# Transposing DMA transfers in place of TensorE transposes in a post-norm attention layer, and a semaphore clear in four parts

**Trace summary.** One profiled execution on the slowest core, in us unless ns is written; L12 is line 12 of the kernel. 1 busy time (PEld: TensorE's weight loads), 2 busy tenths in 40 slices (PEclk: granted clock), 3 DMA queues, 4 the chain that ended last, 5 costly groups with the idle time before them and its releaser, 6 DMA issues.

```text
span 322.2 us, 5942 instructions; the slowest of 8 cores (321.0 to 322.2 us)
## 1 busy us (share of the span) xinstructions
PE 308.6 (96%) x2024; PEld 147.9 (46%) x2024; DVE 185.8 (58%) x367; ACT 138.6 (43%) x240; POOL 58.3 (18%) x57
## 2 busy tenths in 40 slices
PE   6899999999999999999999999998999999989991
PEld 2344444445444454544444455544444554544541
DVE  0033529714899956684033655769346569858555
ACT  1022400014668475544333276445225656404674
POOL 7900000500062448025300000220320000000000
PEclk9999999999999999999999999999999999999998
DMA  4999999999996902964200001422500010220015
GB/s 27 157 146 135 142 177 163 183 168 237 220 170 119 249 3 75 142 205 167 67 2 0 0 2 54 144 65 77 187 2 0 2 49 19 102 95 1 3 65 195
DMA packets 9532, 32.37 MB, mean 100 GB/s; under 512 B 1184, under 2 KB 1184, under 8 KB 9120
## 3 DMA queue, kind: packets, MB, share of 16 engines
q0 software_dynamic: 5040, 16.78, 32.4%
q1 hardware_dynamic: 4320, 14.96, 14.4%
q10 hardware_dynamic: 144, 0.26, 0.2%
HBM read 38.29 MB, written 8.39 MB: 145 GB/s over the span
## 4 chain that ended last, share of the span: by engine, by line
PE 83%; DMA 5%; issue 3%; DVE 3%; ACT 3%; POOL 1%; DVEq 0%; ACTq 0%; POOLq 0%
PE pb L417 17%; PE pb L301 17%; PE pb L457 15%; PE pb L334 9%; PE pb L218 9%; PE pb L209 6%; DMA x_fm<-xt 5%; PE pb L291 4%; PE pb L430 2%; PE pb L394 2%; PE pb L357 1%; ACT sq_out L617 1%; PE pb L373 1%; DVE ssum L821 1%; POOL wv_sb L1116 1%
## 5 line engine op out<-in xcount | busy, mean ns | idle before, releaser
L1100 POOL TENSOR_TENSOR xr<-xr,bo_rows 128x1024 f32<-128x1024 f32 x16 | 38.9, 2444 | 119.1 <-DMA xr<-x 89.3
L417 PE MATMUL pb<-wo_sb,ao_sb 128*128 128x512 bf16 x256 | 56.9, 379 | 1.2 <-DVE ao_sb L847 1.2
L457 PE MATMUL pb<-swt_sb,rc_fm 128*128 128x512 bf16 x248 | 55.5, 379 | 0.0
L545 ACT ACTIVATE k_fm<-pb,bcol_sb 128x512 bf16<-128x512 f32 x28 | 18.9, 686 | 56.8 <-PE pb L291 32.9
L301 PE MATMUL pb<-x_fm,wk_sb 128*128 128x512 bf16 x192 | 43.1, 379 | 0.0
L417 PEld LDWEIGHTS pb<-wo_sb,ao_sb 128*128 128x128 bf16 x256 | 24.5, 98 | 29.6 <-issue 1.6
L457 PEld LDWEIGHTS pb<-swt_sb,rc_fm 128*128 128x128 bf16 x248 | 23.8, 98 | 26.4
L602 ACT ACTIVATE sq_out<-xr,negmean 128x1024 bf16<-128x1024 f32 x16 | 18.4, 1148 | 33.3 <-DVE rc_tm L873 33.3
L884 DVE SCALAR_TENSOR_TENSOR xr<-pb,negmean,xr 128x512 f32<-128x512 f32 x30 | 22.2, 750 | 14.9 <-PE pb L457 14.9
L847 DVE SCALAR_TENSOR_TENSOR ao_sb<-pb,bcol_sb 128x512 bf16<-128x512 f32 x32 | 19.8, 682 | 18.9 <-PE pb L394 18.9
L209 PE MATMUL pb<-wv_sb,x_fm 128*128 128x512 bf16 x128 | 28.4, 379 | 1.8 <-DMA wv_sb<-wv 1.2
(11 more groups left out here) (78 smaller groups left out, 312.0 us busy)
## 6 DMA issues: line engine op xcount, KB each, us to landing
y<-xr SPq DMA_DIRECT2D x15, 512.0 KB, 3.3
xr<-x SPq DMA_DIRECT2D x12, 512.0 KB, 4.6
x_fm<-xt POOLq DMA_DIRECT2D x8, 256.0 KB, 20.3
wv_sb<-wv POOLq DMA_DIRECT2D x8, 256.0 KB, 18.7
wq_sb<-wq POOLq DMA_DIRECT2D x4, 512.0 KB, 29.4
wk_sb<-wk POOLq DMA_DIRECT2D x4, 512.0 KB, 45.6
wo_sb<-wo POOLq DMA_DIRECT2D x1, 2048.0 KB, 63.4
xr<-x POOLq DMA_DIRECT2D x4, 512.0 KB, 26.3
```

The costliest lines, as they stand in the source:

```text
L417: mm = e.matmul(pb[j % 4][:, :], ao[:, s * D + kk * 128: s * D + (kk + 1) * 128], wo[:, kk * D + hf * 512: kk * D + (hf + 1) * 512], start ...
L457: mm = e.matmul(pb[j % 4][:, :], rcf[:, s * D + kk * 128: s * D + (kk + 1) * 128], swt[:, kk * D + hf * 512: kk * D + (hf + 1) * 512], sta ...
L545: e.activation(dst[:, j * GTOK:(j + 1) * GTOK], pb[j if g == 0 else j % 4][:, :], AF.Identity, bias=bcol[:, b0 + j:b0 + j + 1], scale=1.0) ...
L1100: e.tensor_tensor(xr[:, sl * D:(sl + 1) * D], xr[:, sl * D:(sl + 1) * D], bob[:, :], ALU.add).then_inc(s_xb, 1)
```

**Timings so far.**

| | before |
|---|---|
| time, median of 3 runs | 323.42 us (323.39 to 323.57) |
| the profiled execution: time | 323.78 us |
| the profiled execution: span of the slowest core | 322.2 us (cores 321.0 to 322.2) |
| PE busy | 308.6 us (96%), 2024 matmuls |
| DVE busy | 185.8 us (58%) |
| ACT busy | 138.6 us (43%) |
| POOL busy | 58.3 us (18%) |

**Reference program.**

```python
# src (8, 2048, 1024) float32; H = 8 heads, dk = 128, blocks of bs = 64 tokens
q = (src @ Wq + bq).reshape(B, nb, bs, H, dk)      # k and v likewise
scores = jnp.einsum('bnqhd,bnkhd->bhnqk', q, k) * dk ** (-0.5)
probs = jax.nn.softmax(scores, axis=-1)            # 64 keys of the own block
out = jnp.einsum('bhnqk,bnkhd->bnqhd', probs, v).reshape(B, S, D)
x = _layernorm(src + out @ Wo + bo)
x = _layernorm(x + jnp.einsum('bsi,oi->bso', x, jnp.sign(weight)))
```

**Patch.** The centred rows of every tile, and the probabilities of groups 1 to 3, are transposed by DMA transfers (`dma_start` with `transpose=True`) from SBUF to SBUF, all issued by SyncE; the TensorE transposes and the copies out of PSUM for them are gone. Group 0's probabilities are still transposed by TensorE. The feed-forward product and the attention output wait for the transfers' semaphores. SyncE's order is new: the transfers of group 0's centred rows come before the loads of the rows of tiles 4 to 7; stores, probability transfers, loads and the next group's row transfers follow in turn. GpSimd's additions of bo and its last load of transposed x wait for other points of the program. In the last group all of V but its fourth tile comes before the attention output of tiles 0 and 1, and the fourth tile after it. VectorE does the second residual of the last group's second tile before the first tile's output. The semaphores are cleared in four parts, by GpSimd, SyncE, ScalarE and VectorE.

```diff
...
+        s_prT = [sem(f"probsT_in{i}") for i in range(4)]
+        s_rcT = [sem(f"rcT_in{i}") for i in range(4)]
...
         s_ps, s_pt, s_pao = sem("pe_scores"), sem("pe_probsT"), sem("pe_ao")
-        s_po, s_pr, s_pf = sem("pe_oproj"), sem("pe_rcT"), sem("pe_ffn")
+        s_po, s_pf = sem("pe_oproj"), sem("pe_ffn")
         s_av, s_aq, s_ak = sem("act_v"), sem("act_q"), sem("act_k")
-        s_exp, s_art = sem("act_exp"), sem("act_rcT")
+        s_exp = sem("act_exp")
         s_sq1, s_sq2 = sem("act_sq1"), sem("act_sq2")
...
                         got_k(e, g, 7)
-                    e.wait_ge(s_art, 4 * (g - 1) + s + 1)
                 for h in range(H):
...
-            def probs_transpose(g, s):
-                t = 4 * g + s
-                if t == 0:
+            def probs_transpose0(s):
+                if s == 0:
                     e.wait_ge(s_ident, 2)
...
-                    e.wait_ge(s_sub, 4 * g + 2 + s // 2 + 1)
-                e.wait_ge(s_prb, t + 1)
+                    e.wait_ge(s_sub, 2 + s // 2 + 1)
+                e.wait_ge(s_prb, s + 1)
                 bank = pb[6 + s // 2].bitcast(BF16)
...
                 t = 4 * g + s
-                e.wait_ge(s_dpt, t // 2 + 1)
+                if g == 0:
+                    e.wait_ge(s_dpt, 1 if s == 0 else 2)
+                else:
+                    e.wait_ge(s_prT[s], 16 * g)
                 for j in (2 * s, 2 * s + 1):
                     got_v(e, g, j)
-                if s == 1:
-                    e.wait_ge(s_dpt, 2 * g + 2)
-                elif s > 1:
+                if s < 2:
+                    e.wait_ge(s_sub, 4 * g + 2 * s + 2)
+                else:
...
-            def rc_transpose(g, s):
-                e.wait_ge(s_rc, 4 * g + s + 1)
-                e.wait_ge(s_dao, 2 * (4 * g + (2 if s < 2 else 3)) + 2)
-                bank = pb[4 + s].bitcast(BF16)
-                for c in range(NCH):
-                    mm = e.transpose(
-                        bank[:, c * 128:(c + 1) * 128],
-                        rcb[:, s * D + c * 128: s * D + (c + 1) * 128],
-                        ident[:, :])
-                mm.then_inc(s_pr, 1)
...
                     e.wait_ge(s_sign, NCH)
-                e.wait_ge(s_art, t + 1)
+                e.wait_ge(s_rcT[s], 16 * (g + 1))
                 for hf in range(2):
...
                         scores(g, s)
-                elif g == NG - 1:
-                    v(g, 0)
-                    v(g, 1)
                 if g == 0:
                     k(1, 0, 2)
-                    probs_transpose(g, 0)
-                    probs_transpose(g, 1)
+                    probs_transpose0(0)
+                    probs_transpose0(1)
                     k(1, 2, 4)
-                    probs_transpose(g, 2)
-                    probs_transpose(g, 3)
+                    probs_transpose0(2)
+                    probs_transpose0(3)
                     k(1, 4, 6)
...
                     q(g + 1, 0, 8)
-                    probs_transpose(g, 0)
-                    probs_transpose(g, 1)
-                    k(g + 1, 0, 2)
-                    probs_transpose(g, 2)
-                    probs_transpose(g, 3)
-                    k(g + 1, 2, 4)
+                    k(g + 1, 0, 4)
                     attnout(g, 0)
...
-                    probs_transpose(g, 0)
-                    probs_transpose(g, 1)
-                    v(g, 2)
-                    probs_transpose(g, 2)
-                    probs_transpose(g, 3)
-                    v(g, 3)
+                    for s in range(3):
+                        v(g, s)
                     attnout(g, 0)
                     attnout(g, 1)
+                    v(g, 3)
                     oproj(g, 0)
...
                 oproj(g, 2)
-                rc_transpose(g, 0)
                 oproj(g, 3)
-                rc_transpose(g, 1)
                 for s in range(4):
...
                         scores(g + 1, s)
-                    if s < 2:
-                        rc_transpose(g, s + 2)
...
-            def rc_out(t):
-                s = t % 4
-                e.wait_ge(s_pr, t + 1)
-                e.copy(rcf[:, s * D:(s + 1) * D],
-                       pb[4 + s].bitcast(BF16)[:, :]).then_inc(s_art, 1)
...
                 t = 4 * g
-                var1(t)
-                var1(t + 1)
-                rc_out(t)
-                var1(t + 2)
-                rc_out(t + 1)
-                var1(t + 3)
-                rc_out(t + 2)
+                for s in range(4):
+                    var1(t + s)
                 istd2(t)
...
                     exp(t + 4)
-                rc_out(t + 3)
                 istd2(t + 1)
...
-            def probs_out(t):
-                s = t % 4
-                e.wait_ge(s_pt, t + 2)
+            def probs_out0(s):
+                e.wait_ge(s_pt, s + 2)
                 e.tensor_copy(prT[:, s * 512:(s + 2) * 512],
...
                 if g == 0:
-                    probs_out(t)
-                    probs_out(t + 2)
+                    probs_out0(0)
+                    probs_out0(2)
                     for j in range(3):
...
                 elif g < NG - 1:
-                    probs_out(t)
-                    probs_out(t + 2)
                     for s in range(4):
...
                 else:
-                    probs_out(t + 2)
                     ao_out(t)
...
                     sm_norm(t + 7)
-                    probs_out(t + 4)
                     out(t + 2)
...
                     resid2(t)
+                    resid2(t + 1)
                     out(t)
-                    resid2(t + 1)
                     resid2(t + 2)
...
-            e.wait_ge(s_wf[NCH // 2 - 1], 16)
-            e.wait_ge(s_dq1, 8)
-            for t in range(4, NX):
-                load_x(t)
-            for t in range(NT - 1):
+            def probs_transpose(t):
+                s = t % 4
+                e.wait_ge(s_prb, t + 1)
+                e.dma_start(
+                    bass.AP(prT, s * 512, [[4 * 512, 128], [128, 4], [1, 128]]),
+                    prb[:, s * 512:(s + 1) * 512].rearrange(
+                        "p (c f) -> p c f", c=4),
+                    transpose=True).then_inc(s_prT[s], 16)
+            def rc_transpose(t):
+                s = t % 4
+                e.wait_ge(s_rc, t + 1)
+                e.dma_start(
+                    bass.AP(rcf, s * D, [[4 * D, 128], [128, 8], [1, 128]]),
+                    rcb[:, s * D:(s + 1) * D].rearrange(
+                        "p (c f) -> p c f", c=8),
+                    transpose=True).then_inc(s_rcT[s], 16)
+            def store(t):
                 sl = t % NX
...
                             xr[:, sl * D:(sl + 1) * D]).then_inc(s_y[sl], 16)
-                if t + NX < NT:
-                    e.wait_ge(s_y[sl], 16)
-                    load_x(t + NX)
+            for t in range(4):
+                rc_transpose(t)
+            e.wait_ge(s_dq1, 8)
+            for t in range(4, NX):
+                load_x(t)
+            for g in range(NG):
+                t = 4 * g
+                if g == 0:
+                    for s in range(4):
+                        store(t + s)
+                    for s in range(4):
+                        probs_transpose(t + 4 + s)
+                elif g == 1:
+                    store(t)
+                    store(t + 1)
+                    probs_transpose(t + 4)
+                    probs_transpose(t + 5)
+                    store(t + 2)
+                    probs_transpose(t + 6)
+                    store(t + 3)
+                    probs_transpose(t + 7)
+                elif g == 2:
+                    store(t)
+                    probs_transpose(t + 4)
+                    probs_transpose(t + 5)
+                    store(t + 1)
+                    probs_transpose(t + 6)
+                    probs_transpose(t + 7)
+                    store(t + 2)
+                    store(t + 3)
+                else:
+                    for s in range(3):
+                        store(t + s)
+                    continue
+                if g < 2:
+                    for s in range(4):
+                        e.wait_ge(s_y[(t + s) % NX], 16)
+                        load_x(t + NX + s)
+                for s in range(4):
+                    rc_transpose(t + 4 + s)
...
+            e.wait_ge(s_pk, 16)
             e.wait_ge(s_rc, 4)
-            for t in range(4, NX):
+            load_xt(3)
+            e.wait_ge(s_prb, 8)
+            for t in range(4, 12):
                 add_bo(t)
-            e.wait_ge(s_pk, 16)
-            load_xt(3)
-            for t in range(NX, NT):
+            e.wait_ge(s_prb, 12)
+            for t in range(12, NT):
                 add_bo(t)
...
         assert nums == list(range(nums[0], nums[0] + len(nums)))
-        nc.gpsimd.sem_clear(range(nums[0], nums[-1] + 1))
+        cuts = [nums[0] + len(nums) * i // 4 for i in range(4)] + [nums[-1] + 1]
```

(4 more changed lines are left out.)

**Outcome.** The kernel now needs 2.8% less time.

| | before | after |
|---|---|---|
| time, median | 323.5 us (323.39 to 323.75, 4 runs) | 314.5 us (312.9 to 315.62, 4 runs) |
| ratio | | 0.9717 (95% interval 0.967 to 0.9765) |
| profiled execution: time, span of the slowest core | 323.78, 322.2 us | 312.9, 311.3 us |
| profiled execution: median core | 321.4 us | 309.4 us |
| PE busy, matmuls | 308.6 us, 2024 | 298.7 us, 1848 |

The kernel is 9.0 us faster. The time is set by the slowest core (in the executions of these two kernels it is 1.5 to 1.7 us above that core's span), and with the change one core stands apart: over the four executions after, the slowest core is 1.9, 2.8, 3.6 and 4.4 us above the median core, where in 28 executions of the kernel before it is 0.2 to 1.6 us above it in 26, and 2.6 and 2.7 us in two. The median core itself went from 321.2 to 309.6 us, by 11.6 us.

A forecast was written before the change was run, and what follows sets the result against it. TensorE, busy for 96% of the span, was taken to bound the kernel. Savings of 7.2, 5.4, 1.0 and 1.2 us sum to 14.8 us; with the clear's 0.2 us, 323.4 - 15.0 + 0.6 = 309.0 us, between 306.5 and 318.5.

The forecast's parts named there:

- the sum: Savings on TensorE's chain: row and probability transposes and two waits, 14.8 us in all; the clear counted at 0.2 us besides.
- the transfers stay hidden: Group 2's row transfers have 8.3 us, the fourth 8.5 us; up to 3.5 us per tile, in sequence, nothing waits.
- a short wait: Allowance for transfers not wholly hidden: 0.6 us added to the forecast time.
- The rival: Transposing transfers take 6 us per tile and serialize: about 5 us in each of four groups, 328.6 us; slower 0.16.
- 7.2 us for the rows: TensorE's chain: all 16 sets of eight transposes of centred rows go, 0.45 us each, saving 7.2 us.
- 5.4 us for the probabilities: TensorE's chain: 12 of 16 sets of eight probability transposes go, 0.45 us each, saving 5.4 us.
- the two waits: TensorE's waits for the last softmax ahead of a transpose, 1.0 us, and the last group's projection for VectorE, 1.2 us, go.
- the clear: At the kernel's start: clearing semaphores in four parts can give some tenths, counted as 0.2 us.

**Why the kernel became faster by less than was forecast.**

The forecast was 309.0 us, between 306.5 and 318.5 us; the kernel took 314.5 us where the kernel before took 323.5 us. The gain came the way that was forecast, but 9.0 us instead of 14.4 us: 2.7 us of the sum were counted that are not there, and 2.9 us went to something that the forecast did not contain. That the time is still in the range is in part luck: the only way to a longer time that the forecast named was transfers that are not hidden, and the room left for them was used up by one core that lags for another reason.

**The main cause of the gain: TensorE no longer does transposes, and nothing else filled the place.** TensorE was busy for 96% of the span before and is after; 176 of its 2024 matmuls are gone, and its busy time falls from 308.6 to 298.7 us on the profiled cores. With the transposes of the centred rows put back alone the median core took 316.9 us against 309.6 us, so they are worth 7.3 us; before, they were 16 sets of 0.45 us. The probability transposes of groups 1 to 3 were six pieces of 0.45 us, 2.7 us; they were not put back alone, but everything in the change except the row transfers gave 4.3 us on the median core. The waits that went with the rearrangement held 1.0 us (for the last softmax of group 2 ahead of a transpose, on the slowest core; 0 to 0.7 us on others) and 1.2 us (the last group's first projection for VectorE). Together these are 12.0 us, of the 12.2 us by which the slowest core's chain became shorter behind the start of group 0's K.

**The forecast that the transfers stay hidden was right.** It gave each tile 8.3 us before TensorE wants it, and no stall if a tile takes up to 3.5 us, one behind the other; it allowed 0.6 us for a short wait. Measured: 3.1 us from issue to landing for a tile of rows (SyncE is busy 1.22 us with the issue), 2.4 us for a tile of probabilities. The fourth of group 0, which met the other loads, took 6.1 to 8.3 us on the eight cores and cost 0.2 us on one. The rival, 6 us per tile one behind the other and 328.6 us in all, did not come about. The Trainium skill ("DMA: Bandwidth & Descriptors", Latency and other measured facts) gives transposing transfers 261 GB/s with a non-contiguous middle dimension and about 350 to 400 GB/s in the contiguous case, 0.7 to 1.0 us for 256 KB as an estimate. The trace has three to four times that for a single tile, and half the bytes took 2.4 us, so most of the 3.1 us does not go with the size.

**The term of the sum that was mis-sized: the probabilities.** The forecast put 7.2 us for the rows, 5.4 us for the probabilities, 1.0 and 1.2 us for the two waits and 0.2 us for the clear. It took the piece "0.45 us, eight transposes" as one tile's for rows and for probabilities alike, and multiplied by 12. A tile of rows has eight transposes of 128 x 128, but a tile of probabilities has four; the eight in the piece are two tiles, whose transposes stood side by side. Twelve tiles are six pieces, 2.7 us and not 5.4 us. With that, the sum without the clear is 12.1 us instead of 14.8 us. The rows of before had it, 64 matmuls for 16 tiles of probabilities against 128 for the rows:

```profile
L430 PE MATMUL pb<-ident,rc_tm 128*128 128x128 bf16 x128 | 9.8, 219 | 0.0
...
L373 PE MATMUL pb<-ident,probs 128*128 128x128 bf16 x64 | 5.0, 219 | 1.0 <-DVE probs L829 1.0
```

The median core went from 321.2 to 309.6 us, 11.6 us.

**The step that was missing: a moved load held up TensorE's instructions, on one core or another.** The change moved GpSimd's last load of transposed x, 1 MB, from behind four additions of bo, at 126.8 us, to the moment when group 0's fourth tile is centred, 116 us. TensorE's instructions come, by the records of one DMA queue (that it is TensorE's is inferred), in blocks of 16 KB, and one of these is fetched at 112 to 116 us. On 21 of 24 traced cores it went ahead of the load, on eight of them by 1.0 to 1.3 us only. On the other three it came at 126.5 to 128.7 us, when the load's packets ended. All three stood at the same matmul: one 0.8 us, and two 2.0 and 2.2 us, after which the clock stayed at 1.2 GHz long enough to cost 1.7 and 1.5 us more. The time is that of the slowest core, so one core in eight is enough. With this load alone issued 3 to 4 us later the kernel took 311.59 us (ratio 0.9635, 0.9623 to 0.9647) instead of 314.5 us, and no core was over 0.6 us above the median core; with the loads of rows moved instead it took 313.55 us, with cores up to 4.4 us above the median. The difference, 2.9 us, is the rest of the miss: 309.0 us forecast, 2.7 us for the sum, 2.9 us for the lag, which gives 314.6 us against 314.5 us.

The Trainium skill ("Runtime: NRT & Kernel Launch", Instruction fetch mechanics) says that each engine's instructions are refilled in blocks of 16 KiB over a DMA queue of its own, and that the cost at a boundary is mostly hidden. The size of the packets agrees. That it is hidden holds on most cores; three traced cores stood 0.8, 2.0 and 2.2 us.

**The clear in four parts** was counted at 0.2 us. Alone in the kernel before it made 323.28 us of 323.5 us (ratio 0.9985, 0.997 to 0.9999), which fits but would fit 0.9 us as well; the first load is issued 0.31 us sooner. In the changed kernel, with the clear in one part again, the median core took 310.3 us, against 309.6 to 309.9 us in the changed kernel and in its three variants that only move loads. That hints at 0.4 to 0.7 us there, more than was counted; why, no run shows.

**What stays open.** The stall was seen on three cores in two traces, both of variants that leave the 1 MB load where the change put it; in the traced execution of the changed kernel itself the slowest core (1.9 us above the median core, clock 0.998) lost its time to a wait of 2.8 us for the weights of V in the first 20 us. Its other three executions have no trace; their slowest cores had mean clocks of 0.988 to 0.993, as the two stalled cores had, but some cores without a lag have 0.992 too. So that the fetch is what held them is shown by the effect of moving the load, not core by core. Two executions of the variant with the rows moved have lags of 1.9 and 2.3 us at a clock of 0.998, which look like the late start. The kernel before has two such lags in 28 executions. Why a core starts late, and whether the change makes it more frequent, was not tried. How the queues are served, so that a block stays behind a load of another queue, no trace shows; the load was not moved back to the place of before.

**What to carry to other kernels.**

Where TensorE bounds the span, count its transposes in pieces of the chain of waits, and check how many instructions a piece holds per tile before multiplying. Here DMA transposes of 128 x 1024 bf16 with some 8 us of slack took that time off TensorE for nothing; 3.1 us was the usual time to landing, and up to 8.3 us beside other loads. On several cores look at every core's span, not the median time alone: a gain that one straggler takes back is a different problem from a gain that is not there. Time that TensorE loses to "issue" in the middle of a stream of matmuls is a reason to look at the instruction queue and at what large load was issued just ahead of the late block; here moving that load by 3 to 4 us was all that was needed.

**What the runs showed of the hardware that was not expected.**

- A block of 16 KB of instructions, fetched at 112 to 116 us on most cores, was fetched at 126.5 to 128.7 us on three cores of two profiled executions, after the packets of a 1 MB load of GpSimd's queue had run there from 118 or 119 us on. TensorE (the queue is inferred to be its own) stood 0.8, 2.0 and 2.2 us, each time at the same matmul.
- After 2.04 us without work inside the stream of matmuls TensorE's granted clock fell: mean 0.64 in the 4.8 us that followed, in which 15 matmuls were done where another core did 24. After 2.2 us it fell as well, after 0.8 us it did not. Nor did it after a wait of 2.8 us at 11.3 us, near the start of the kernel after, so the length of the gap does not decide alone.
- A transposing transfer from SBUF to SBUF took SyncE 1.22 us to issue for 128 x 1024 and 1.18 us for 128 x 512 bf16; they landed after 3.1 and 2.4 us.
